# Finishing each tile of the second experts by itself, four steps behind its loads

## The diff under test

Each tile gets its own inverse deviation (one column instead of two per instruction), its last VectorE step one step after its mean and variance, and its scatter in that same step. The last VectorE step of tile `j-4` now stands ahead of the work on tile `j-3`. The loop has two steps fewer.

```diff
 def order_four():
-    return [("h_more",)] + [("h_expert", j) for j in range(NS_H + 6)] + [("h_end",)]
+    return [("h_more",)] + [("h_expert", j) for j in range(NS_H + 4)] + [("h_end",)]
...
 # VectorE
+            if 0 <= j - 4 < NS_H:
+                n = j - 4
+                z, l = k.hz.of(n), k.lnh[n // 2 % 3]
+                w.wait_ge(at("h_cen", n), at("h_rs", n), at(f"i_hxg{n % HG}", n))
+                dv.scalar_tensor_tensor(z.ap[:, :], z.ap[:, :], l["rs"][:, n % 2:n % 2 + 1], k.hxg.of(n).ap[:, :], ALU.mult, ALU.add).then_inc(*did("h_res", n))
             if 0 <= j - 3 < NS_H:
...
-                if last_of_two(n):
-                    dv.tensor_scalar(l["ve"][:, 0:i + 1], l["mv"][:, 0:i + 1, 1], EPS, None, ALU.add).then_inc(*did("h_ve", n // 2))
+                dv.tensor_scalar(l["ve"][:, i:i + 1], l["mv"][:, i:i + 1, 1], EPS, None, ALU.add).then_inc(*did("h_ve", n))
...
-            for n in ended(j):
-                z, l = k.hz.of(n), k.lnh[n // 2 % 3]
-                w.wait_ge(at("h_cen", n), at("h_rs", n // 2), at(f"i_hxg{n % HG}", n))
-                dv.scalar_tensor_tensor(z.ap[:, :], z.ap[:, :], l["rs"][:, n % 2:n % 2 + 1], k.hxg.of(n).ap[:, :], ALU.mult, ALU.add).then_inc(*did("h_res", n))
...
 # GpSimd: scatter, then load of tile j+3, then gather of tile j-1 (both as before), then the power
-            if 0 <= j - 6 < NS_H:
-                n = j - 6
+            if 0 <= j - 4 < NS_H:
+                n = j - 4
 
                 w.wait_ge(at("h_res", n), at(f"i_out{(n - 1) % HZ}", n - 1) if n else None)
...
-            if 0 <= j - 3 < NS_H and last_of_two(j - 3):
-                p, l = (j - 3) // 2, k.lnh[(j - 3) // 2 % 3]
-                c = (j - 3) % 2 + 1
-                w.wait_ge(at("h_ve", p), at("mhalf", 0))
-                po.tensor_tensor(l["rs"][:, 0:c], l["ve"][:, 0:c], k.mhalf[:, 0:c], ALU.pow).then_inc(*did("h_rs", p))
+            if 0 <= j - 3 < NS_H:
+                n = j - 3
+                i, l = n % 2, k.lnh[n // 2 % 3]
+                w.wait_ge(at("h_ve", n), at("mhalf", 0))
+                po.tensor_tensor(l["rs"][:, i:i + 1], l["ve"][:, i:i + 1], k.mhalf[:, 0:1], ALU.pow).then_inc(*did("h_rs", n))
```

## What the kernel has to compute

```python
h = relu(einsum('td,edf->etf', xt, w1) + b1[:, None, :])
y = einsum('etf,efd->etd', h, w2) + b2[:, None, :]
moe_out = einsum('te,etd->td', combine, y)      # one expert and one weight per token
x = _layernorm(x + moe_out, ln2_g, ln2_b)       # (x - mu) * rsqrt(var + 1e-5) * g + b
...
x = x1 + x                                      # outer residual, the output
```

## Where the time went without the edit

| what | value |
|---|---|
| median of 3 runs | 2372.93 us (2372.87 to 2376.6) |
| the profiled execution, its own time | 2371.25 us |
| its span in the profile | 2369.4 us |
| TensorE busy | 2052.0 us (87%) |
| VectorE busy | 1528.3 us (65%) |
| ScalarE busy | 1161.4 us (49%) |
| GpSimd busy | 1068.6 us (45%) |
| first row load of the second experts starts | 2181.40 us |
| last scatter starts | 2365.70 us |

### Its profile

One profiled execution on the slowest core, in us unless ns is written; L12 is line 12 of the kernel. 1 busy time (PEld: TensorE's weight loads), 2 busy tenths in 40 slices (PEclk: granted clock), 3 DMA queues, 4 the chain that ended last, 5 costly groups with the idle time before them and its releaser, 6 DMA issues.

```text
span 2369.4 us, 33728 instructions
## 1 busy us (share of the span) xinstructions
PE 2052.0 (87%) x11536; PEld 1110.3 (47%) x11536; DVE 1528.3 (65%) x3276; ACT 1161.4 (49%) x2719; POOL 1068.6 (45%) x840
## 2 busy tenths in 40 slices
PE   7999998989999999985688976889999998873997
PEld 4555555555555555552346853323333332231764
DVE  4347768686868677675955546667666766434776
ACT  5576666666666665742112431455555554540221
POOL 2007556574747475664675532103122210126676
PEclk9999999999999999997899988899999999996998
DMA  8315443425200000004134742111111150203232
GB/s 267 106 54 189 147 152 112 148 89 170 76 24 1 20 1 19 1 16 143 51 132 153 217 131 76 41 34 46 50 48 44 40 198 14 75 12 107 79 92 76
DMA packets 175730, 204.61 MB, mean 86 GB/s; under 512 B 19305, under 2 KB 157417, under 8 KB 175306
## 3 DMA queue, kind: packets, MB, share of 16 engines
q1 hardware_dynamic: 124442, 121.75, 16.1%
q0 software_dynamic: 16752, 45.84, 6.4%
q10 hardware_dynamic: 34368, 34.87, 4.4%
HBM read 83.75 MB, written 114.46 MB: 84 GB/s over the span
## 4 chain that ended last, share of the span: by engine, by line
PE 60%; DVE 14%; POOL 9%; ACT 9%; issue 5%; DMA 2%; SPq 1%; POOLq 0%; DVEq 0%; ACTq 0%
PE ps L1883 11%; POOL prod L849 8%; ACT m_pt L2042 6%; PE ps L608 4%; PE ps L581 4%; PE ps L567 3%; PE ps L592 3%; PE ps L618 3%; DVE sc L861 3%; PE ps L1897 3%; PE ps L2244 3%; DVE pb L732 3%; PE ps L1305 3%; PE ps L2252 2%; PE ps L1841 2%
## 5 line engine op out<-in xcount | busy, mean ns | idle before, releaser
L1974 DVE TENSOR_REDUCE m_mx<-ps 128x2 f32<-128x1024 f32 x256 | 311.6, 1224 | 172.1 <-PE ps L1862 171.5
L732 DVE CUSTOM_DVE_ANT_0 pb<-ps,bias,snl 128x128 f32<-128x128 f32 (+3 forms) x512 | 260.3, 546 | 225.2 <-PE ps L581 222.0
L2042 ACT ACTIVATE m_pt<-ps 128x1024 f32<-128x1024 f32 x256 | 260.5, 1024 | 289.2 <-PE ps L1883 289.2
L849 POOL TENSOR_TENSOR prod<-qs,kvs 128x1024 f32<-128x1024 f32 x120 | 283.6, 2391 | 169.2 <-issue 133.0
L849 POOL TENSOR_TENSOR prod<-sc,kvs 128x1024 f32<-128x1024 f32 x120 | 280.3, 2367 | 101.3 <-ACT sc L967 85.9
L1883 PE MATMUL ps<-m_q,m_k 32*128 32x512 f32 x1024 | 274.2, 647 | 50.8 <-ACT m_pt L2042 39.9
L927 ACT ACTIVATE pb<-pb,mst 128x129 f32<-128x129 f32 (+3 forms) x512 | 283.4, 559 | 16.9 <-DVE mst L732 14.9
L1862 PE MATMUL ps<-m_k,m_q 32*128 32x512 f32 x1024 | 276.4, 660 | 8.8 <-DVE m_mx L1974 8.3
L2061 POOL DMA_INDIRECT m_yg<-ye_scratch,e_pos x64 | 63.3, 989 | 270.2 <-DVE m_x L1962 232.9
L581 PE MATMUL ps<-kz,qT 64*128 64x128 f32 (+3 forms) x1024 | 184.0, 438 | 0.0
L592 PE MATMUL ps<-ident,pb 128*128 128x128 f32 x1280 | 179.9, 280 | 0.6 <-DVE mst L732 0.4
(11 more groups left out here) (330 smaller groups left out, 3834.0 us busy)
## 6 DMA issues: line engine op xcount, KB each, us to landing
xh_scratch<-zt SPq DMA_DIRECT2D x43, 768.0 KB, 8.5
xe_scratch<-zt ACTq DMA_DIRECT2D x32, 1024.0 KB, 4.6
ye_scratch<-e_ys SPq DMA_DIRECT2D x36, 256.0 KB, 2.1
hw_w<-in_w SPq DMA_DIRECT2D x16, 512.0 KB, 6.1
xin<-in_x SPq DMA_DIRECT2D x8, 512.0 KB
y_scratch<-e_y SPq DMA_DIRECT2D x8, 512.0 KB, 3.2
m_x<-y_scratch SPq DMA_DIRECT2D x8, 512.0 KB, 4.0
x1c_scratch<-e_x SPq DMA_DIRECT2D x8, 512.0 KB, 3.4
```

The source lines that it names most:

```text
L732: dv.tensor_tensor_reduce(pb.ap[:, j, SEG[t]:SEG[t] + n], rS.of(("S", b, p, t, j)).ap[:, 0:n], k.bias[:, h, CAUSAL[t]:CAUSAL[t + 1]], -1.0 ...
L849: e.tensor_tensor(out, one, two, ALU.mult).then_inc(*k.c.did(*product_done(step, b, t, u)))
L1974: dv.tensor_reduce(x.ap[:, t, 64 * half:64 * half + 64].rearrange("p (i r) -> p i r", i=2)[:, :, 16], score_ring(k, b).of((b, g, t, half)) ...
L2042: ac.activation(p.ap[:, 2 * half:2 * half + 2, :], k.qE.of((b, g, kt, half)).ap, ACT.Exp).then_inc(*did("m_exp", b, g, kt, half))
```

## Timing with the edit

Slower: a run takes 1.3% more time than it did.

The changed kernel is slower: 2407.47 us (median of 8 runs, 2400.24 to 2409.69) against 2375.37 us for the kernel before in the same comparison (8 runs), a ratio of 1.0128 with a 95% interval of 1.0112 to 1.0144. By the ratio that is about 30 us.

A forecast was written before the change was run, and what follows sets the result against it. GpSimd's queue was taken to bound the last stage: from 2201.7 us, 32 steps of 5.2 us and six of about 3.9 put the last scatter at 2391.5, 26 us later; forecast 2397 us, range 2381 to 2409.

The forecast's parts named there:

- the round trip: Between a tile's power and its scatter on GpSimd: VectorE's last step falls between them, 0.08 + 0.48 + 0.35 us, GpSimd idle.
- GpSimd's queue: Last stage: scatter, load, gather and power follow each other with only 0.30 us of issue per DMA, setting the pace.
- The extra power: GpSimd's queue in the last stage: one more power per pair of tiles, 0.73 us.
- the shorter end: End of the last stage: two steps of delay fall away, 8 us faster if only this remains.
- way to a faster kernel: Last stage: GpSimd keeps up with TensorE at 4.1 us per tile, about 2365 us; faster by over 0.2%: chance 0.06.
- the first scatter: Start of the scatters in the last stage: from 2209.9 to 2201.7 us, two steps earlier at about 4.1 us each.
- The loop: GpSimd's step per tile in the last stage: instructions, issue and waiting for VectorE add up to 5.2 us.
- The power of one column: GpSimd's power for a single tile in each step: taken as 0.73 us.
- The handover from VectorE to the scatter: From the end of VectorE's last step to GpSimd's next DMA: 0.35 us per tile.
- The scatter itself: GpSimd's scatter instruction in each step of the last stage: 1.01 us per tile.
- the last six: Final steps of the last stage, which have no load: about 3.9 us each, leading to 2391.5 us.
- the sum: Last stage: 32 steps of 5.2 us and six of about 3.9 put the last scatter 26 us later.

## Looking back

### Why the prediction was right, and which of its terms were mis-sized

**The cause is the round trip, shown by moving one block.** The prediction held that GpSimd's queue sets the pace of the last stage, and that the change puts the power of a tile directly ahead of the scatter that needs it, with VectorE's last step between them. After the change GpSimd stands idle for 0.87 to 1.14 us between power and scatter in nearly every tile, where a scatter had about 0.2 to 0.3 us ahead of it before. When the scatter alone was moved behind the load and the gather of the same step, with every instruction kept, the kernel went from 1.0128 to 0.9988 of the time before, and a tile from 5.48 to 4.37 us. So the loss was not the finishing of single tiles, but the place of one instruction in an in-order queue.

**The extra power was rightly a side cost.** Put into the kernel before by itself, one power per tile instead of one per pair cost 0.26% (0.06 to 0.45%), about 6 of the 30 us. With the round trip hidden, the shorter end pays for it. The prediction's way to a faster kernel, a round trip hidden behind the issuing at TensorE's 4.1 us per tile, did not come about even then: with the scatter moved a tile took 4.37 us.

**The shorter end is real.** The prediction took 8 us for the two steps that fall away at the end. In the changed kernel the first scatter came 20.0 us after the first load, where 20.3 had been forecast and 28.5 were measured before the change: 8.5 us. With the power left out, so that nothing on GpSimd comes between VectorE's work and the scatter, the stage was 9.4 us shorter than before, 7.5 of them up to the first scatter, and the kernel took 0.9936 of the time (0.9916 to 0.9957).

**The loop was forecast at 5.2 us per tile and measured at 5.05, then 5.48, with a mean of 5.39 over 32 tiles.** Three of its terms were off. The power of one column took 0.58 us instead of the 0.73 read from the kernel before, where it has two columns. The handover from VectorE to the scatter was 0.29 us at first, but 0.57 us later, where 0.35 had been read from a single wait. The scatter itself took 1.06, later 1.22 us instead of 1.01. Together 32 tiles took 172.5 us (2208.39 to 2380.91) instead of the forecast 166.4; the last six took 22.7 instead of at most 23.4. So the predicted time, 2397 us, is below the measured 2407.47, which lies near the upper end of the range of 2381 to 2409, and the stage grew by 30.9 us instead of the 25.8 of the sum. That the forecast came this near was in part luck: in the later tiles the 0.15 us too much for the power made up for a third of the 0.43 us missing from the handover and the scatter. Part of the distance in the times is none of the change: the kernel before itself measured 2375.37 us in the comparison, and 2372.93 in the runs that the prediction started from.

**Before the change GpSimd led TensorE only by little.** The prediction took GpSimd's queue as what sets the pace of this stage. In the kernel before, the first 33 scatters come 4.24 us apart on average, but the chain that ended last runs through TensorE from 2186 to 2292 us, mostly at 4.10 us per tile, so the two were nearly level. After the change GpSimd's loop of 5.05 us and more is clearly the longer one, so the sum did not suffer from it.

**TensorE's idle time was no cause.** After the change TensorE waits 31.9 us for row loads in this stage (17.7 before), and one could read that as loads that come too late. With the loads two tiles earlier 14.3 us of it went away and 15.4 us of waiting for VectorE came in its place; the kernel stayed at 1.0109 of the time before.

**What stays open** is why the handover switches from 0.29 to 0.57 us during the stage. With VectorE's bias step placed between its last step and the step that reads two tiles from SBUF, the scatter went back from 1.22 to 1.06 us, but the switch of the handover remained. It came at the same tiles as in the changed kernel: long in tile 6 and from tile 9 to 32 (counted from 0), short in the others up to 34. With the power left out the handover was also mostly short (0.28 us) at first, and long (0.54 to 0.57 us) in tile 6 and in most tiles from 9 to 15. With the loads two tiles earlier tile 7 was long in place of tile 6. So the switch needs neither the round trip nor this order of VectorE's steps. The Trainium skill, in "SBUF — State Buffer", section "SBUF: two separate sides", says that VectorE, in an operation with two SBUF inputs, and a GpSimd operation that reads SBUF exclude each other at a shared port. The traces bear this out only in part: a scatter that starts 0.19 us into such a step of 0.48 us takes 0.16 us longer, though 0.29 us of the step are left, and one that started 0.03 us into it (at 2265.54) took the short 1.06 us. The other 0.27 us per tile are not explained by it here.

### What to carry to other kernels

An engine that runs in order should not hold a producer and its consumer next to each other when another engine's work stands between them: put independent instructions between the two, here 2.5 us of DMA issuing that had to run anyway. Shortening a software pipeline takes away delay at the end once (8.5 us here) but is paid for in every step if a round trip thereby becomes bare (about 1 us x 38). When every engine gets less busy at the same time after a change, look first for a pair of waits that point at each other, and only then for a slower instruction.

### What the runs showed of the hardware that was not expected

- An indirect DMA on GpSimd has about 0.30 us of issue ahead of it when it follows another one, and 0.17 to 0.20 us when it follows a power. So part of the issue seems to hide behind the power: 39 powers instead of 20 added 9.1 us of busy time, but only 6.4 us to the stage.
- The power on 128x1 elements is shown with 0.72 to 0.74 us when GpSimd had stood waiting for its input, and with 0.57 to 0.59 us in most tiles directly behind an indirect DMA, though a few rows there have 0.67 to 0.86 us. The Trainium skill, in "Perfetto Trace Analysis", section "GPSIMD Engine Instruction", advises to time GpSimd by the distance from start to start and not by the span of a row; this spread for one and the same instruction agrees with that, and the loop lengths above were taken so.
- From the end of VectorE's step to the start of the scatter that waits for it there are two values, 0.29 and 0.57 us, that stay for many tiles on end.
